# Exponential without a bias operand, score operands tile-major in DRAM, and output projections half a period later in a feed-forward, attention, feed-forward block

**Trace summary.** How to read it: one execution, slowest core, us unless ns; L and a number is a source line. 1 busy time by engine, 2 the same in 40 slices (tenths; PEclk the granted TensorE clock), 3 DMA queues, 4 the chain that set the end, 5 groups by cost and what they waited for, 6 DMA issues and landing times.

```text
span 464.0 us, 6630 instructions
## 1 busy us (share of the span) xinstructions
PE 382.6 (82%) x2191; PEld 156.5 (34%) x2191; DVE 298.5 (64%) x1031; ACT 302.1 (65%) x372; POOL 69.9 (15%) x157
## 2 busy tenths in 40 slices
PE   0368568559699999999999999999999999996753
PEld 0234234323132433323333333333333333332432
DVE  5899999873537466464755655665556655566795
ACT  1121122146579889898898989898998989983120
POOL 5012322331020211202211110010100101000100
PEclk9985875757879999999999999999999999998587
DMA  5000033343620311213121120000000010000000
GB/s 171 0 1 0 2 114 113 108 137 92 161 74 23 92 40 54 61 31 90 35 58 53 42 73 21 1 0 2 1 1 1 0 47 6 1 6 8 6 6 17
DMA packets 37424, 20.28 MB, mean 44 GB/s; under 512 B 3403, under 2 KB 36491, under 8 KB 37387
## 3 DMA queue, kind: packets, MB, share of 16 engines
q1 hardware_dynamic: 36811, 19.43, 14.3%
q10 hardware_dynamic: 576, 0.39, 0.3%
HBM read 10.37 MB, written 9.44 MB: 43 GB/s over the span
## 4 chain that ended last, share of the span: by engine, by line
PE 54%; ACT 15%; DVE 13%; SPq 8%; issue 4%; DMA 4%; POOL 1%; DVEq 0%; ACTq 0%; POOLq 0%
PE ps L1113 19%; ACT prob L935 14%; PE ps L1095 13%; SPq L458 5%; PE ps L344 4%; PE ps L301 4%; PE ps L298 4%; DMA parts_dram<-partsT 3%; PE ps L333 2%; PE ps L379 2%; PE ps L1121 2%; DVE bscale L231 1%; PE ps L471 1%; SPq L447 1%; DMA X<-x 1%
## 5 line engine op out<-in xcount | busy, mean ns | idle before, releaser
L935 ACT ACTIVATE prob<-ps,minus_bound 128x1024 f32<-128x1024 f32 x256 | 269.1, 1115 | 43.6 <-PE ps L1095 42.0
L1113 PE MATMUL ps<-prob,Vop 128*32 128x512 f32 x1024 | 139.9, 619 | 0.8 <-issue 0.8
L1095 PE MATMUL ps<-Qop,Kop 32*128 32x512 f32 x512 | 101.0, 509 | 17.9 <-ACT prob L935 12.0
L1095 PEld LDWEIGHTS ps<-Qop,Kop 32*128 32x128 f32 x512 | 41.9, 186 | 146.4 <-ACT prob L935 118.6
L350 DVE SCALAR_TENSOR_TENSOR X<-ps,X 128x128 f32<-128x128 f32 x32 | 9.3, 290 | 51.7 <-PE ps L344 51.5
L344 PE MATMUL ps<-wdT,hT 128*128 128x128 f32 (+1 forms) x192 | 33.9, 320 | 6.4 <-ACT hT L215 6.4
L284 POOL TENSOR_TENSOR rstd<-moments,eps 128x1 f32<-128x1 f32 x48 | 9.2, 191 | 190.9 <-DVE moments L479 126.6
L298 PE MATMUL ps<-wguT,xT 128*128 128x352 f32 x64 | 32.2, 590 | 3.9 <-ACT xT L215 3.8
L215 ACT COPY xT<-ps 128x128 f32<-128x128 f32 x21 | 5.6, 267 | 45.0 <-PE ps L371 27.2
L1113 PEld LDWEIGHTS ps<-prob,Vop 128*32 128x32 f32 x1024 | 20.4, 109 | 40.5 <-issue 36.0
L344 PEld LDWEIGHTS ps<-wdT,hT 128*128 128x128 f32 (+1 forms) x192 | 28.1, 220 | 13.0 <-ACT hT L215 10.4
(11 more groups left out here) (93 smaller groups left out, 460.5 us busy)
## 6 DMA issues: line engine op xcount, KB each, us to landing
parts_dram<-partsT SPq DMA_DIRECT2D x48, 128.0 KB, 1.9
Kop<-parts_dram SPq DMA_DIRECT2D x64, 64.0 KB, 2.2
Qop<-parts_dram SPq DMA_DIRECT2D x48, 64.0 KB, 2.3
parts_dram<-partsT SPq DMA_DIRECT2D x32, 64.0 KB, 1.7
X<-x SPq DMA_DIRECT2D x2, 512.0 KB, 6.0
Qop<-parts_dram SPq DMA_DIRECT2D x4, 256.0 KB, 5.0
out<-X SPq DMA_DIRECT2D x1, 512.0 KB, 2.9
out<-X SPq DMA_DIRECT2D x8, 64.0 KB, 1.6
```

The lines of the kernel that those rows point to most:

```text
L935: a.activation(prob[:, step % SLOTS, 2 * pr:2 * pr + 2, :], ps[pr][:, :, :], ACT.Exp, bias=minus_bound[:, 0:1], scale=SM_SCALE).then_inc(p ...
L1095: last = pe.matmul(ps[pr][:, q, :], Kop[r0:r0 + ROWS, b, k, st * P:(st + 1) * P], Qop[r0:r0 + ROWS, b, k, half * QC:(half + 1) * QC], star ...
L1113: last = pe.matmul(ps[2][32 * j:32 * j + 32, u % 2, :], Vop[u % 2][:, st, j, :], prob[:, step % SLOTS, j, :], start=(st == 0), stop=(st == ...
```

**Starting point.**

| what | value |
|---|---|
| median of 3 runs | 465.7 us |
| the profiled execution's own time | 465.86 us |
| its span | 464.0 us |
| TensorE matmul busy | 382.6 us (82%) |
| ScalarE busy | 302.1 us (65%) |
| VectorE busy | 298.5 us (64%) |
| granted TensorE clock, mean | 0.905 of full |
| chain that ended last | TensorE 54%, ScalarE 15%, VectorE 13%, SyncE's queue 8%, DMA 4% |
| first and last exponential start | 99.3 us, 419.5 us |
| TensorE and ScalarE busy from 325 to 350 us | 24.45 us and 22.54 us of 25 |

**Task.**

```python
def ffn(x, w_gate, w_up, w_down):
    gate, y = fp4_linear(x, w_gate), fp4_linear(x, w_up)
    return fp4_linear(silu(gate) * y, w_down)

def attn(x, W_q, W_k, W_v, W_o):          # 16 heads of 8
    q = rope((x @ W_q.T).reshape(B, L, 16, 8))
    k = rope((x @ W_k.T).reshape(B, L, 16, 8))
    v = (x @ W_v.T).reshape(B, L, 16, 8)
    weights = softmax(einsum("blhd,bshd->bhls", q, k) / sqrt(8))
    return einsum("bhls,bshd->blhd", weights, v).reshape(B, L, 128) @ W_o.T

x = x + 0.5 * ffn(layernorm(x), ...)
x = x + attn(layernorm(x), ...)
x = x + 0.5 * ffn(layernorm(x), ...)
```

**Patch.** The exponential loses its bias operand of -28; V and the column of ones beside it are scaled by 2^-40 in its place. The DRAM buffer holds each tile's four groups side by side, so a load reads 32 rows of 2 KB, where it read 32 rows of 4 runs of 512 bytes; a tile is stored by eight DMAs of 64 KB, where five carried the same bytes. Heads are grouped by another order of the weights' rows. In the last 8 units the transpose and projection of an output tile move from phases 0 and 4 of a period to phases 8 and 10 of the one ahead, with their copy, residual and statistics.

```diff
+ORDERS = [(0, 0, 0), (0, 1, 1), (0, 2, 0), (0, 3, 1), (1, 0, 0), (1, 1, 1), (1, 2, 1), (1, 3, 0)]
+STORES = 16 * len(ORDERS)
...
-        parts_dram = nc.dram_tensor("parts_dram", [B, 2 * ROWS * H, L], F32, kind="Internal").ap()
+        parts_dram = nc.dram_tensor("parts_dram", [B, 2 * ROWS * G, NT * NG * P], F32, kind="Internal").ap()
...
-            dst = parts_dram[b, :, cols].rearrange("(q s p) n -> p q s n", q=2, s=4)
+            dst = parts_dram[b, :, cols].rearrange("(q s e) (k n) -> q e k s n", q=2, s=4, k=NG)
             sp.wait_ge(low_ready, i + 1)
-            sp.dma_start(dst[:, 0, 0:2], partsT[:, r, 0]).then_inc(parts_stored[r], 16)
-            sp.dma_start(dst[:, 1, 0:2], partsT[:, r, 1]).then_inc(parts_stored[r], 16)
-            sp.dma_start(dst[:, 0, 2:4], partsT[:, r, 0]).then_inc(parts_stored[r], 16)
-            for k in range(2):
-                sp.dma_start(dst[:, 1, 3 - k], partsT[:, r, 1, k]).then_inc(parts_stored[r], 16)
+            for q, s, k in ORDERS:
+                sp.dma_start(dst[q, :, :, s], partsT[:, r, q, k]).then_inc(parts_stored[r], 16)
             sp.wait_ge(parts_stored[r], STORES * (i // RING + 1))
...
-            view = parts_dram[b, qk * ROWS * H:(qk + 1) * ROWS * H, cols].rearrange("(r k m) n -> m r k n", k=NG, m=G)
+            view = parts_dram[b, :, first * NG * P:last * NG * P].rearrange("(q r m) c -> q m r c", q=2, m=G)
             for m in range(G):
-                sp.dma_start(operand[32 * m:32 * m + ROWS, b, :, cols].bitcast(F32), view[m]).then_inc(sem, 16)
+                dst = operand[32 * m:32 * m + ROWS, b, first:last].rearrange("r t k n -> r (t k n)")
+                sp.dma_start(dst.bitcast(F32), view[qk, m]).then_inc(sem, 16)
...
-            i = p - (MIXED - 1)
+            i = p - (MIXED - 2)
             return [i] if 3 <= i < 3 * QT else []
...
+            d_low(g, NT - 3)
             d_squares(g, NT - 1, 1)
-            for t in range(NT - 3, NT):
+            for t in range(NT - 2, NT):
                 d_low(g, t)
...
                 a.activation(prob[:, step % SLOTS, 2 * pr:2 * pr + 2, :], ps[pr][:, :, :], ACT.Exp,
-                             bias=minus_bound[:, 0:1], scale=SM_SCALE).then_inc(probs_ready, 1)
+                             scale=SM_SCALE).then_inc(probs_ready, 1)
...
-                for p in at_phase(e, 1):
+                for p in at_phase(e, 9):
                     for i in late_outputs(p):
                         w_copy(a, i, i % 2, b1)
...
+                for p in at_phase(2 * step, 8):
+                    for i in late_outputs(p):
+                        pe.wait_ge(gu_used, p + 1)
+                        w_transpose(pe, i, b1)
+                for p in at_phase(2 * step, 10):
+                    for i in late_outputs(p):
+                        w_project(pe, i, i % 2, b1[:, P:2 * P])
```

More of the change, by code:

```diff
@@ L33 @@
 PART = G * 16
-STORES = 5 * 16
+ORDERS = [(0, 0, 0), (0, 1, 1), (0, 2, 0), (0, 3, 1), (1, 0, 0), (1, 1, 1), (1, 2, 1), (1, 3, 0)]
+STORES = 16 * len(ORDERS)
 VG = G * DH
@@ L37 @@
 SM_SCALE = 1.0 / float(np.sqrt(DH))
-BOUND = 28.0
-NORM_LIMIT = (BOUND / SM_SCALE) ** 2
+BOUND_BITS = 40
+NORM_LIMIT = (BOUND_BITS * float(np.log(2.0)) / SM_SCALE) ** 2
 PRED = float(np.float32(1.0 - 2.0 ** -24))
@@ L106, in program @@
         eps = sb("eps", [P, 1])
-        one = sb("one", [P, 1])
-        minus_bound = sb("minus_bound", [P, 1])
+        bound = sb("bound", [P, 1])
         wt0 = sb("wt0", [P, FJ * D])
@@ L135, in program @@
         V = sb("V", [P, B * NT * D])
-        Kop = sb("Kop", [P, B, NG, L], F32R)
-        Qop = sb("Qop", [P, B, NG, L], F32R)
+        Kop = sb("Kop", [P, B, NT, NG, P], F32R)
+        Qop = sb("Qop", [P, B, NT, NG, P], F32R)
         Vop = [sb(f"Vop{i}", [P, NT, G, 32]) for i in range(2)]
@@ L439, in d_store, with load @@
         def d_store(sp, b, t):
-            i, cols = b * NT + t, slice(t * P, (t + 1) * P)
+            i, cols = b * NT + t, slice(t * NG * P, (t + 1) * NG * P)
             r = i % RING
-            dst = parts_dram[b, :, cols].rearrange("(q s p) n -> p q s n", q=2, s=4)
+            dst = parts_dram[b, :, cols].rearrange("(q s e) (k n) -> q e k s n", q=2, s=4, k=NG)
             sp.wait_ge(low_ready, i + 1)
-            sp.dma_start(dst[:, 0, 0:2], partsT[:, r, 0]).then_inc(parts_stored[r], 16)
-            sp.dma_start(dst[:, 1, 0:2], partsT[:, r, 1]).then_inc(parts_stored[r], 16)
-            sp.dma_start(dst[:, 0, 2:4], partsT[:, r, 0]).then_inc(parts_stored[r], 16)
-            for k in range(2):
-                sp.dma_start(dst[:, 1, 3 - k], partsT[:, r, 1, k]).then_inc(parts_stored[r], 16)
+            for q, s, k in ORDERS:
+                sp.dma_start(dst[q, :, :, s], partsT[:, r, q, k]).then_inc(parts_stored[r], 16)
             sp.wait_ge(parts_stored[r], STORES * (i // RING + 1))
-        def load(sp, operand, qk, b, cols, sem):
-            view = parts_dram[b, qk * ROWS * H:(qk + 1) * ROWS * H, cols].rearrange("(r k m) n -> m r k n", k=NG, m=G)
+        def load(sp, operand, qk, b, first, last, sem):
+            view = parts_dram[b, :, first * NG * P:last * NG * P].rearrange("(q r m) c -> q m r c", q=2, m=G)
             for m in range(G):
-                sp.dma_start(operand[32 * m:32 * m + ROWS, b, :, cols].bitcast(F32), view[m]).then_inc(sem, 16)
+                dst = operand[32 * m:32 * m + ROWS, b, first:last].rearrange("r t k n -> r (t k n)")
+                sp.dma_start(dst.bitcast(F32), view[qk, m]).then_inc(sem, 16)
         def w_transpose(pe, i, bank):
@@ L488, in program @@
         F2 = B * NT
-        CONSTS = 9
+        CONSTS = 8
         ATTN_FREE = 2
@@ L536, in one_tile @@
             def one_tile(b, t):
-                cols = slice(t * P, (t + 1) * P)
                 d_store(sp, b, t)
-                load(sp, Kop, 1, b, cols, first_loaded[b] if t < QT else keys_loaded[b][t - QT])
+                load(sp, Kop, 1, b, t, t + 1, first_loaded[b] if t < QT else keys_loaded[b][t - QT])
                 if t < QT or b:
-                    load(sp, Qop, 0, b, cols, first_loaded[b] if t < QT else second_loaded[b])
+                    load(sp, Qop, 0, b, t, t + 1, first_loaded[b] if t < QT else second_loaded[b])
             def by_heads(b):
@@ L547, in by_heads @@
                 with sp.If(sp.value_load(by_maximum[0:1, b:b + 1]) > 0):
-                    with sp.Fori(0, H) as h:
+                    with sp.Fori(0, G) as m, sp.Fori(0, NG) as k:
+                        h = m * NG + k
                         sp.wait_ge(head_done[b], h + 1)
-                        view = parts_dram[b].rearrange("(q s h) n -> q h s n", q=2, h=H)
+                        view = parts_dram[b].rearrange("(q r m) (t k n) -> q m k r t n", q=2, m=G, k=NG, n=P)
                         for qk, stage in enumerate([q_stage, k_stage]):
-                            src = view[qk, bass.ds(h, 1)].rearrange("h s n -> (h s) n")
-                            sp.dma_start(stage[0:ROWS, :], src).then_inc(head_loaded[b], 16)
+                            src = view[qk, bass.ds(m, 1), bass.ds(k, 1)].rearrange("m k r t n -> (m k r) t n")
+                            sp.dma_start(stage[0:ROWS, :].rearrange("r (t n) -> r t n", t=NT), src).then_inc(head_loaded[b], 16)
                         src = V[:, b * NT * D:(b + 1) * NT * D].rearrange("p (t c) -> p t c", t=NT)
@@ L557, in by_heads @@
                         sp.wait_ge(head_split[b], h + 1)
-                        for k in range(2):
-                            dst = shift_dram[k, bass.ds(h + b * H, 1), :].rearrange("h (t p) -> p (h t)", p=P)
+                        for j in range(2):
+                            dst = shift_dram[j, bass.ds(h + b * H, 1), :].rearrange("h (t p) -> p (h t)", p=P)
                             with nc.allow_non_contiguous_dma("the rare way"):
-                                sp.dma_start(dst, row_split[:, k, :]).then_inc(head_stored[b], 16)
+                                sp.dma_start(dst, row_split[:, j, :]).then_inc(head_stored[b], 16)
                         sp.wait_ge(head_stored[b], h * 32 + 32)
-                        for k in range(2):
-                            sp.dma_start(q_stage[ROWS + k:ROWS + k + 1, :],
-                                         shift_dram[k, bass.ds(h + b * H, 1), :]).then_inc(head_shift[b], 16)
+                        for j in range(2):
+                            sp.dma_start(q_stage[ROWS + j:ROWS + j + 1, :],
+                                         shift_dram[j, bass.ds(h + b * H, 1), :]).then_inc(head_shift[b], 16)
             for t in range(NT):
                 one_tile(0, t)
-            load(sp, Qop, 0, 0, slice(QC, L), second_loaded[0])
+            load(sp, Qop, 0, 0, QT, NT, second_loaded[0])
             by_heads(0)
@@ L587, in _ @@
             g.memset(eps[:, :], EPS).then_inc(consts_set, 1)
-            g.memset(one[:, :], 1.0).then_inc(consts_set, 1)
-            g.memset(minus_bound[:, :], -BOUND).then_inc(consts_set, 1)
```

(48 more changed lines are left out.)

**Outcome.** New time over old: 1.0045, so close to no change.

The changed kernel takes 467.38 us (median of 20 runs, 465.84 to 468.32) against 464.85 us (median of 20 runs, 462.99 to 467.98) of the kernel before. The ratio is 1.0045, with a 95% interval from 1.0028 to 1.0062: slower by 0.45%, which is 2.1 us by this ratio and 2.5 us by the medians. That is small beside what moved inside.

The account below looks back on a forecast made before the run. It took SyncE's serial round to bound the start, and TensorE and ScalarE in turns to bound attention. Stores and loads +8, exponential -5, projections -6 and joined score pairs -3 sum to -6 us: 460 us, range 449 to 471.

Parts of the forecast that it names:

- SyncE's serial round: Ahead of the first attention's second unit: issues of 0.5 to 0.6 us, last store landing in 1.7 us, then loads, set pace.
- Stores and loads, +8 us: SyncE's queue, 8 tiles: three more store issues each add 12 us, cheaper load issues return 6 us; +8 us taken.
- The exponential, -5 us: ScalarE inside attention: without bias operand 60 to 90 ns less each, about 60 exponentials on the chain, -5 us.
- The projections, -9 us: Second attention: TensorE work moved from heavy to light steps gives -6 us, score pairs running together -3 us more.
- The way to the other side: Loads cost as before, light steps lack room: +12 and -4 us, 474 us; slower by over 1% given 0.22.

**Why the prediction was wrong.**

It said 460 us, faster by about 1%, in a range of 449 to 471. The time, 467.4 us, lies in the range and on the other side of the kernel before: slower by 2.5 us. The main cause is the DRAM layout: alone it takes the kernel from 465.0 to 477.0 us, and with it alone put back the changed kernel takes 455.9 us. The layout costs 12.0 us, the exponential gives 9.5 us (465.0 to 455.5 when changed alone), and the later projections nothing that can be measured (465.4 us alone, ratio 1.0012 with an interval from 0.9989 to 1.0034). The sum of the three is +2.8 us; measured +2.5.

**What bounds the start.** The prediction put the start of attention on SyncE's serial round: issue the stores of a tile, wait for their landing, issue its loads. That was right: the last key load that the first unit of attention waits for landed at 135.34 us instead of 123.33, and the first unit's output came 12.0 us later.

**Stores and loads, +8 us: right in sign, too small.** It took +12 us for three more store issues and -6 us for cheaper loads at most, and settled on +8, which is 2 us above that sum; the layout alone measured +12.0. The loads did get cheaper, by more than assumed (0.42 us an issue, from 0.60, where 0.47 was the hope). What it missed is that the new stores are dearer: 0.60 us each where it assumed about 0.5, and 1.97 us to land instead of 1.70. It took an issue to cost the same whatever it carries; the runs show that the pattern counts. From the first store issue of a tile to the landing of its last went from 3.95 to 6.55 us (58.19 to 64.74 in the changed kernel), the eight load issues from 5.1 to 3.65: tiles 0 to 3 pay 1.15 us each, tiles 4 to 7, with four loads, 1.8 us, 11.8 us in all. With only the number of stores raised from five to eight, in the old layout and with the same bytes, the kernel took 474.6 us against 463.9: the count alone costs 10.3 us by the ratio. The rest is a sum of rows and not a run of its own: the dearer form of the new stores (seven issues of 0.17 us and 0.27 us of landing, 1.5 us a tile) ate the gain of the loads, 1.45 us with eight of them and about 0.8 us with four. The Trainium skill's page "DMA: Bandwidth & Descriptors", section "Anatomy of one DMA — SWDGE (gpsimd) path", gives about 50 ns for the sequencer's dispatch and a small, variable time for building the descriptors, of DMAs that GpSimd issues. The DMAs of this kernel go out on SyncE's queue, where the median issue of each kind held the queue for 0.40 to 0.60 us, with 0.04 us to the next: here the measured time decides.

**The exponential, -5 us: right sign, half the size.** The prediction took 60 to 90 ns off one exponential, by a slope of 0.83 to 0.88 ns a column, and multiplied by the 60 exponentials that the chain of waits crosses. The duration fell by 92 ns. The upper end of the slope is what its two rows give (466 ns for 352 columns, 267 ns for 128: 0.89 ns a column, hence 52 ns less); no row of the kernel before shows the lower end, which came true. The Trainium skill's page "ScalarE: Activation LUTs", section "What ACT_TABLE_LOAD costs", says that each `[128,1]` pointer operand adds about 93 ns to an ACTIVATE; the trace agrees (1115 against 1023 ns). The mis-sized term is the count: 9.5 us came back, as if 103 of the 256 had been shortened on the path.

The chain undercounts the exponentials, because some of the wait for them stands in its rows of TensorE. A unit of the first attention (eight steps, each of two pairs of score matmuls, two exponentials and a product with V) took 19.5 us before and 18.7 after (from 149.82 to 169.28, and from 148.23 to 166.98, with the exponential alone). The chain showed two of these pairs of exponentials in it, 4 times 0.09 us, but four of the unit's eight steps got shorter, by 0.17 to 0.20 us each. Where the other two pairs count, the chain has score matmuls, whose second pair waits until an exponential has freed its buffer: these rows fell from 0.74 to 0.55 us and from 0.67 to 0.48. What did not come back of the 23.6 us that the 256 exponentials gave up turned mostly into waits for scores: idle time ahead of exponentials rose from 43.6 to 55.8 us.

**The projections, -9 us: this is the step that failed.** The prediction took 0.76 us of TensorE (a transpose and an output projection) out of heavy steps, full of other matmuls, and let it vanish in light steps, where TensorE waits for ScalarE anyway, for -6 us, and added -3 us for score matmuls that no longer wait and run together. Done alone the move left the time as it was: 465.4 against 465.0 us. The heavy steps did get shorter, by 7.4 us over the last eight units (the second attention), even a little more than the 6.8 us that were hoped for at most. But the light steps had no room to hide the work: the steps that had no extra work before, most of which took it, grew by 3.8 us, and the steps with gate or up matmuls, whose work hadn't changed, by 4.9 us. In one period, 14.4 us before and 14.6 after, the step that took the projection grew by 0.48 us, as much as the projection's own 0.49.

Why the steps with unchanged work grew is not shown. The timelines of one period only suggest a reason: in the kernel before, ScalarE ran six exponentials without a gap there (6.25 us), from the end of the first light step on. With the copy and the projection among them it no longer did, and it waited for scores ahead of most pairs. Which of the two moved pieces matters wasn't tried. It isn't that the exponential had to be shorter first: with both parts and the old layout the kernel took 455.9 us, with the shorter exponential alone 455.5. Nor did score matmuls run together for this move: TensorE was busy with them for 101.0 us before and for 99.8 us with the projections moved alone, but for 92.3 us with the exponential shortened alone.

**The way to the other side.** The prediction's strongest way to a slower time was +12 us for stores and -4 us for the rest, 474 us, if the loads cost as much to issue as before and the light steps leave no room. The +12 came true for another reason than named: the loads did get cheaper, and the new stores dearer. That the light steps leave no room was borne out. The rest gave -9.5 us instead of -4, nearly all of it from the exponential. So the sign turned on the projections, counted at -9 us, and on 4 us of stores, less 4.5 us that the exponential gave beyond its estimate. That the time fell inside the range is partly luck, as these errors cancel in part.

**What to carry to other kernels.**

When a round of DMAs is serial on one queue, count issues before bytes: the same 512 KB a tile in eight stores instead of five cost more than cheap loads gave back. A layout that makes one side of a round trip cheaper can make the other side dearer in number and in form, so price both sides from rows of the same form. Where two engines alternate, the chain's rows of one engine can hold waits for the other: an instruction that gets shorter can give more than its count on the chain, here 9.5 us where the count said about 5. Work moved into steps that seem to have room can come back in their neighbours: sum all steps of a period before counting it as a gain.

**What the runs showed of the hardware.**

The time that an issue holds SyncE's queue depends on the pattern and not only on size. All of 64 KB: a store of 128 rows of 512 bytes into 128 equally spaced DRAM rows took 432 ns (median), the same bytes into 32 DRAM rows of four adjacent runs each 602 ns; a load of 128 runs of 512 bytes 598 ns, of 32 runs of 2 KB 421 ns. Stores of twice the bytes, in the kernel before, took 0.40 to 0.50 us (medians by line). The landing moved with the pattern: 1.7 against 2.0 us for the stores, about 2.3 against 2.0 us for the loads. And a bias operand in SBUF costs an exponential of 128x1024 92 ns of 1115.
